# A fused embedding and mixture-of-experts kernel: routing by 16-column products, slot-pair turns for x5, expert units of 3, 2, 4 and 2 tiles

**Profile.** The page is one execution under the profiler, slowest core; times in us unless marked ns, Lnnn a source line. Parts: engine busy times, 40 slices in busy tenths (PEclk is TensorE's granted clock), DMA queues, the critical chain, the costliest instruction groups (busy, mean ns, idle before and its releaser), DMA issues.

```text
span 856.9 us, 16008 instructions
## 1 busy us (share of the span) xinstructions
PE 727.7 (85%) x4863; PEld 542.7 (63%) x4863; DVE 587.8 (69%) x2216; ACT 490.3 (57%) x923; POOL 436.1 (51%) x457
## 2 busy tenths in 40 slices
PE   4599999999983399735599999999999999999994
PEld 2367777776752266524377776777767777777773
DVE  2758899998886255656777777877778777765421
ACT  1356656565522266403367787667867678775652
POOL 4643448783655400265647666676666654222321
PEclk9599999999975599955589999999999999999998
DMA  7900000000000122200112221123202222022320
GB/s 238 358 22 12 8 15 22 23 18 4 4 4 3 44 88 88 62 20 8 23 37 56 62 62 25 40 62 63 61 12 54 61 63 56 14 54 61 62 61 13
DMA packets 49534, 43.69 MB, mean 51 GB/s; under 512 B 19962, under 2 KB 45066, under 8 KB 49066
## 3 DMA queue, kind: packets, MB, share of 16 engines
q1 hardware_dynamic: 40666, 36.33, 16.7%
q0 software_dynamic: 7200, 4.17, 2.4%
q10 hardware_dynamic: 1584, 2.18, 0.8%
HBM read 31.65 MB, written 13.47 MB: 53 GB/s over the span
## 4 chain that ended last, share of the span: by engine, by line
PE 45%; DVE 14%; ACT 9%; issue 7%; DMA 0%; DVEq 0%; POOL 0%; POOLq 0%; ACTq 0%
PE psum L521 9%; PE psum L1012 8%; PE psum L1013 6%; ACT scratch L607 3%; PE psum L1199 3%; PE psum L990 2%; PE psum L496 2%; ACT L607 2%; ACT L553 2%; PE psum L983 2%; PE psum L447 2%; DVE stats L1354 2%; PE psum L1181 1%; DVE xt L680 1%; DVE mv L1357 1%
## 5 line engine op out<-in xcount | busy, mean ns | idle before, releaser
L607 ACT ACTIVATE scratch<-psum,fb 128x584 f32<-128x584 f32 x256 | 177.3, 744 | 98.8 <-PE psum L1013 96.8
L422 POOL TENSOR_TENSOR prob<-prob,scratch 128x292 f32<-128x292 f32 x112 | 81.1, 724 | 151.7 <-DVE scratch L852 147.0
L521 PE MATMUL psum<-scratch,w_fw 128*64 128x292 f32 (+1 forms) x1024 | 143.0, 401 | 0.1
L382 POOL DMA_INDIRECT uu<-expert_out,slot_i x80 | 82.5, 1031 | 86.1 <-issue 76.2
L1012 PE MATMUL psum<-kh,fw_hi 128*128 128x292 f32 x352 | 105.9, 324 | 10.9 <-ACT scratch L607 10.8
L943 POOL DMA_INDIRECT slots_buf<-xt,slot_i x80 | 81.8, 1023 | 58.0 <-DVE slot_i L1594 36.4
L521 PEld LDWEIGHTS psum<-scratch,w_fw 128*64 128x64 f32 x1024 | 89.4, 136 | 27.6 <-DVE scratch L852 5.2
L1013 PE MATMUL psum<-kh,fw_lo 128*128 128x292 f32 x352 | 93.0, 291 | 0.0
L929 POOL DMA_INDIRECT emb<-in_table,w_ids x64 | 63.1, 986 | 55.4 <-DVE stats L1354 34.0
L1012 PEld LDWEIGHTS psum<-kh,fw_hi 128*128 128x128 f32 x352 | 67.0, 190 | 27.5 <-ACT scratch L607 16.0
L1256 ACT ACTIVATE prob<-psum 128x292 f32<-128x292 f32 (+1 forms) x160 | 54.8, 395 | 30.5 <-PE psum L1066 30.5
(11 more groups left out here) (262 smaller groups left out, 1698.2 us busy)
## 6 DMA issues: line engine op xcount, KB each, us to landing
X<-share_buf SPq DMA_DIRECT2D x16, 584.0 KB, 5.9
X<-share_buf SPq DMA_DIRECT2D x16, 512.0 KB, 7.7
slots_buf<-zeros SPq DMA_DIRECT2D x8, 352.0 KB
expert_out<-zeros SPq DMA_DIRECT2D x8, 352.0 KB, 4.4
X<-slots_buf SPq DMA_DIRECT2D x16, 128.0 KB, 2.0
expert_out<-X SPq DMA_DIRECT2D x16, 128.0 KB, 1.7
out<-H SPq DMA_DIRECT2D x16, 128.0 KB
X<-in_patches ACTq DMA_DIRECT2D x1, 1728.0 KB, 7.2
```

The lines of the kernel that those rows point to most:

```text
L382: pool.indirect_dma_start(yg[b % 2][0:rows, s, :], None, expert_out, bass.IndirectOffsetOnAxis(slot_i[0:rows, b, (s + 1) % SLOTS:(s + 1) % ...
L422: pool.tensor_tensor(total[b % 2][:, 0:RIGHT], total[b % 2][:, 0:RIGHT], part[m % PARTS], ALU.add).then_inc(sem("summed"), 1)
L521: last = pe.matmul(bank(6 + n % 2)[h * D:(h + 1) * D, 0:z], w["fw2"][:, e * J + j, :], hid[(J * n + j) % (J * UNITS)][:, h, 0:z], start=(j ...
L607: act.activation(hid[(J * n + j) % (J * UNITS)], both(2 + 2 * j), ACT.Gelu, bias=fb1[:, e * J + j:e * J + j + 1]).then_inc(sem("gelu"), 1)
```

**Old kernel.**

| what | value |
| --- | --- |
| time, median of 3 (lowest to highest) | 858.92 us (858.61 to 859.94) |
| the profiled execution: time, span | 858.71 us, 856.9 us |
| busy share of the span: PE, DVE, ACT, POOL | 85%, 69%, 57%, 51% |
| 482 to 700 us (second pass, steady): PE busy of 218 us, granted clock | 206.22 us, 1.00 |
| the router's products of two sequences in the chain of waits | at 509.22 and 536.11 us, 26.89 us apart |
| 353 to 417 us (from the last expert units to the first block 4 work): PE busy of 64 us | 31.85 us |
| granted clock in 353 to 385, 385 to 417, 417 to 450 us | 0.62, 0.50, 0.72 |
| VectorE's idle time before L626 at 291.60 us | 11.46 us, ended by POOL fw_lo L968 (4.51 us long) |
| first "up" product of the expert units (L1012) | 294.58 us; PE had waited 2.44 us for DVE qst L1606 |

**Reference program.**

```
h = concat([patches @ tok_W.T + b, table[x_txt] + pe])     # [16, 548, 64]
h = h + attention_block(layernorm(h))                      # relu attention, MLP of 128, layernorm
xn = layernorm(h)                                          # block 2: top-1 of 8 experts, capacity 1370
  buf[expert, place] = xn ; y = relu(buf @ w1 + b1) @ w2 + b2 ; h += y[expert, place] * prob
x = layernorm(h)                                           # block 3: 16 heads of 4, linear attention over the tokens
  h += gelu(((q @ (norm(k).T @ norm(v) / 548)) + x) @ Wp + bp) + x
x5 = layernorm(h) ; xn = layernorm(x5)                     # block 4: top-2 of 8 experts, every expert on every token
  logits = x5 @ Wr + br ; h += sum over the top 2 of share * (gelu(xe @ W1 + b1) @ W2 + b2)
```

**Change tried.**

- Router: the weight's high and low parts lie side by side in one tile of 16 columns; 5 products of 16 columns take the place of 10 of 8, and VectorE adds the two halves of the logits in an operation of its own.
- x5: turned in fp32 in slot pairs (3 turns for 5). ScalarE takes the high part out of PSUM on 64 partitions, once for each half, and VectorE subtracts it from PSUM into the other 64 partitions, in two operations where there was one.
- Expert units: 32 units of 3, 2, 4 and 2 tiles of each expert. The gathers of sequence 0 wait for 16 units (5 tiles of each expert), of sequence 1 for 24 (9 tiles), of sequence 2 for all 32.
- Image path: patches in three loads; products of the two halves of the sequences alternate, on two column halves of TensorE; the later steps go by halves too; an activation with Sqrt stands ahead.
- The split of fw1 in two parts stands in the lists of the first pass, its low part on VectorE and not on POOL.
- The lists' tables have other numbers, and single steps are moved by tables of their own. A store of an expert unit is issued 7 loads later, before 8.

```diff
-def in_order(stages, middle, squeeze, others=()):
+def in_order(stages, moved, others=()):
 
     plan = []
     for when, name in stages:
         for b in range(NB):
-            plan.append((middle + b * PERIOD + (when - middle) * squeeze.get(b, 1.0), len(plan), name, b))
+            plan.append((when + b * PERIOD + moved.get((name, b), 0), len(plan), name, b))
     for when, name, k in others:
-        plan.append((when, -1, name, k))
+        plan.append((when + moved.get((name, k), 0), -1, name, k))
     return [(name, b) for _, _, name, b in sorted(plan)]
...
+        wr_both = sb("wr_both", [P, 2 * E], F32R)
+        split["wr"] = (wr_both[:, 0:E], wr_both[:, E:2 * E])
...
+        B_START, B_STEP, B_READY = -17.25, 2, -66
...
-        B_STEPS = [(e, c) for c in range(0, ET, 4) for e in range(E)]
+        B_STEPS = [(e, c, t) for c, t in ((0, 3), (3, 2), (5, 4), (9, 2)) for e in range(E)]
         NU = len(B_STEPS)
-        FIRST_UNITS = 2 * E
+        NEEDED_UNITS = (2 * E, 3 * E, NU)
...
-                if b <= 1 and slots[0] == 0:
-                    stored(pool, (FIRST_UNITS, NU)[b])
+                if b < len(NEEDED_UNITS) and slots[0] == 0:
+                    stored(pool, NEEDED_UNITS[b])
...
-            def t5(b, h):
-                banks.take(pe, TURN2, sem("xs5"), 2 * b + h + 1)
+            def t5(b):
+                banks.take(pe, TURN2, sem("xs5"), 2 * (b + 1))
                 pe.wait_ge(sem("norm5"), (b + 1) * PER["norm5"])
-                turn_some(pe, hl5[b % 2], 1, range(h, SLOTS, 2)).then_inc(sem("t5"), 1)
-
-            def t5_even(b):
-                t5(b, 0)
-
-            def t5_odd(b):
-                t5(b, 1)
+                for k in range(2):
+                    pe.transpose(bank(1)[:, k * P:(k + 1) * P], x5[:, 2 * k:2 * k + 2, :].rearrange("p s c -> p (s c)"), ident[:])
+                pe.transpose(bank(1)[0:D, LEFT:RIGHT], x5[0:N_IMG, IMG, :], ident[0:N_IMG, 0:N_IMG]).then_inc(sem("t5"), 1)
 
             def route(b):
                 banks.take(pe, TURN2, sem("route_a"), b * PER["route_a"] + 1)
                 pe.wait_ge(sem("xs5"), 2 * (b + 1))
                 for s in range(SLOTS):
                     at0 = s % 2 * ODD + s // 2 * P
-                    for k in range(2):
-                        last = pe.matmul(bank(1)[:, s * E:(s + 1) * E], xs5[b % XS5][:, at0:at0 + P], split["wr"][k][:], start=(k == 0), stop=(k == 1))
+                    last = pe.matmul(bank(1)[:, s * 2 * E:(s + 1) * 2 * E], xs5[b % XS5][:, at0:at0 + P], wr_both[:], start=True, stop=True)
                 last.then_inc(sem("route_prod"), 1)
...
-            def high5(b):
-                act.wait_ge(sem("norm5"), b * PER["norm5"] + 4)
-                if b >= 2:
-                    act.wait_ge(sem("t5"), 2 * (b - 1))
-                act.activation(hl5[b % 2][:, :, 0:D].bitcast(F32R), x5, ACT.Identity).then_inc(sem("high5"), 1)
-
             def stack5(b, h):
-                act.wait_ge(sem("t5"), 2 * b + h + 1)
+                act.wait_ge(sem("t5"), b + 1)
                 if b >= XS5:
                     act.wait_ge(sem("up"), J * POS * (b - XS5 + 1))
                     act.wait_ge(sem("route_prod"), b - XS5 + 1)
-                z = SIDES[h]
-                act.activation(xs5[b % XS5][:, h * ODD:h * ODD + z], bank(1)[:, 0:z], ACT.Identity).then_inc(sem("xs5"), 1)
+                side, cols = slice(h * D, (h + 1) * D), slice(h * ODD, h * ODD + SIDES[h])
+                act.activation(xs5[b % XS5][side, cols], bank(1)[side, 0:SIDES[h]], ACT.Identity).then_inc(sem("high5"), 1)
...
-                    dve.wait_ge(sem("high5"), b)
+                    dve.wait_ge(sem("t5"), b)
                 st(dve.reciprocal(rs[:], sd1[b % 2][:]))
                 st(dve.tensor_tensor(zt[:], H[:, b], bc(mv2[b % 2][:, :, 0], D), ALU.subtract))
                 st.sync()
                 st(dve.tensor_tensor(ratio[b % 2][:], sd1[b % 2][:, 1, :], rs[:, 0, :], ALU.mult))
                 st(dve.tensor_tensor(x5, zt[:], bc(rs[:, 1, :], D), ALU.mult))
-
-            def low5(b):
-                st = Steps(dve, sem("norm5"), "norm5", b, 4)
-                dve.wait_ge(sem("high5"), b + 1)
-                h = hl5[b % 2]
-                st(dve.tensor_tensor(h[:, :, D:2 * D].bitcast(F32R), x5, h[:, :, 0:D], ALU.subtract))
                 st.close()
+
+            def low5(b, h):
+                dve.wait_ge(sem("high5"), 2 * b + h + 1)
+                side, other, cols = slice(h * D, (h + 1) * D), slice((1 - h) * D, (2 - h) * D), slice(h * ODD, h * ODD + SIDES[h])
+                high = xs5[b % XS5][side, cols].bitcast(F32)
+                dve.tensor_tensor(xs5[b % XS5][other, cols], bank(1)[side, 0:SIDES[h]], high, ALU.subtract).then_inc(sem("xs5"), 1)
+
+            def low5_even(b):
+                low5(b, 0)
+
+            def low5_odd(b):
+                low5(b, 1)
...
-                st(dve.tensor_tensor(lg[:], by_slot(1, E), bc(ratio[b % 2][:], E), ALU.mult))
+                st(dve.tensor_tensor(lg_pair[:], by_slot(1, 2 * E), bc(ratio[b % 2][:], 2 * E), ALU.mult))
+                st.sync()
+                st(dve.tensor_tensor(lg[:], lg_pair[:, :, 0:E], lg_pair[:, :, E:2 * E], ALU.add))
...
-                if u >= 2 * XL:
-                    store_unit(sp, u - 2 * XL)
-            for u in range(NU - 2 * XL, NU):
+                if u >= STORE_LAG:
+                    store_unit(sp, u - STORE_LAG)
+            for u in range(NU - STORE_LAG, NU):
...
-            pool.wait_ge(sem("high_w"), 2)
-            pool.tensor_tensor(split["fw1"][1][:], fw1, split["fw1"][0][:].bitcast(F32), ALU.subtract).then_inc(sem("low_w"), 1)
             pool_second(pool)
...
-            pe.wait_ge(sem("patches_in"), 64)
+            pe.wait_ge(sem("patches_in"), 48)
+            for k in range(KC):
+                if k % (KC // PATCH_LOADS) == 0:
+                    pe.wait_ge(sem(f"patches_in{k // (KC // PATCH_LOADS)}"), 16)
+                for h in range(2):
+                    last = pe.matmul(bank(h)[h * D:(h + 1) * D, 0:NB * N_IMG // 2], w["tok_w"][:, k, :], patches[:, k, h * NB * N_IMG // 2:(h + 1) * NB * N_IMG // 2],
+                                     start=(k == 0), stop=(k == KC - 1))
+                    if k == KC - 1:
+                        last.then_inc(sem(f"patch_prod{h}"), 1)
+
             for h in range(2):
-                for k in range(KC):
-                    last = pe.matmul(bank(h)[0:D, 0:NB * N_IMG // 2], w["tok_w"][:, k, :], patches[:, k, h * NB * N_IMG // 2:(h + 1) * NB * N_IMG // 2],
-                                     start=(k == 0), stop=(k == KC - 1))
-            last.then_inc(sem("patch_prod"), 1)
-
-            pe.wait_ge(sem("img_t"), 2)
-            for b in range(NB):
-                last = pe.transpose(bank(2 + b // 8)[0:N_IMG, (b % 8) * D:(b % 8 + 1) * D], img_t[:, b * N_IMG:(b + 1) * N_IMG], ident[0:D, 0:D])
-            last.then_inc(sem("img_turn"), 1)
+                pe.wait_ge(sem("img_t"), h + 1)
+                for b in range(8 * h, 8 * h + 8):
+                    last = pe.transpose(bank(2 + h)[0:N_IMG, (b % 8) * D:(b % 8 + 1) * D], img_t[:, b * N_IMG:(b + 1) * N_IMG], ident[0:D, 0:D])
+                last.then_inc(sem("img_turn"), 1)
...
-                    for h, (a, z) in enumerate(((0, LEFT), (LEFT, n))):
+                    for h, (a, z) in enumerate(((0, left(t)), (left(t), n))):
...
-                pe.transpose(bank(6 + u % 2)[:, 0:P], by[u % 2][:, 0:P], ident[:])
-                rows = P if c + 4 <= ET else D
-                pe.transpose(bank(6 + u % 2)[:, P:P + rows], by[u % 2][0:rows, P:2 * P], ident[0:rows, 0:rows]).then_inc(sem("b_back"), 1)
+                last = pe.transpose(bank(6 + u % 2)[:, 0:P], by[u % 2][:, 0:P], ident[:])
+                if t > 2:
+                    rows = P if t == 4 else D
+                    last = pe.transpose(bank(6 + u % 2)[:, P:P + rows], by[u % 2][0:rows, P:2 * P], ident[0:rows, 0:rows])
+                last.then_inc(sem("b_back"), 1)
...
-            act.dma_start(patches, i["patches"]).then_inc(sem("patches_in"), 16)
+            for q in range(PATCH_LOADS):
+                part_k = slice(q * KC // PATCH_LOADS, (q + 1) * KC // PATCH_LOADS)
+                act.dma_start(patches[:, part_k, :], i["patches"][:, part_k, :]).then_inc(sem(f"patches_in{q}"), 16)
             for n in EARLY[EARLY_BY_SP:]:
                 act.dma_start(w[n][:], i[n]).then_inc(sem("early_in"), 16)
             act.wait_ge(sem("zero_set"), 1)
-            act.wait_ge(sem("patch_prod"), 1)
+            act.activation(sd3[0][:, 0:1], eps_t[:, 0:1], ACT.Sqrt)
+            act.wait_ge(sem("patches_in"), 48)
             for h in range(2):
-                act.activation(img_t[:, h * NB * N_IMG // 2:(h + 1) * NB * N_IMG // 2], bank(h)[0:D, 0:NB * N_IMG // 2], ACT.Identity, bias=w["tok_b"][:]).then_inc(sem("img_t"), 1)
-            act.wait_ge(sem("img_turn"), 1)
```

(70 more changed lines are left out.)

99 lines of the change are left out of this document (54 added, 45 removed), and 3 rows, old and new, of the table PE_MOVED.

**Effect.** Change in run time: +1.7%.

The changed kernel takes 872.72 us (median of 8 runs, 870.41 to 876.19) against 858.71 us (median of 8) before: a ratio of 1.0169, 95% interval 1.0149 to 1.0189. It is 1.7% slower, where 2.5% faster was forecast. The profiled execution took 875.75 us, with a span of 873.6 us; it is one of the longer ones.

What follows compares the result with a forecast made beforehand. It took TensorE to bound the steady second pass (206.22 of 218 us busy). Terms -12 - 5 - 1 + 3 - 2 - 5 = -22 us gave 837 us, 8 times in 10 between 825 and 851.

Steps and rivals of the forecast that it cites:

- TensorE is the bound, so 0.9 us less work is 0.9 us less time: Steady second pass: half the router products and two fewer x5 turns save 0.9 us a sequence, -12 us over some 14.
- the added VectorE operations stay in its idle time: Steady second pass: VectorE, busy about three quarters of this stretch, takes the added operations in its idle time.
- The gap behind the expert units: Between expert units and block 3: gather after 9 of 11 tiles lets kv_b start sooner, -5 us; shorter x5 chain, -1.
- the price of 32 units: Expert units: units of 3, 2, 4 and 2 tiles take 69 us against 66 before, +3 us.
- The start: Image path: alternating halves, earlier loads and a table loaded ahead save 7 us, counted -5 as gathers share loaded DMA queues.
- the earlier units: Expert units: VectorE, free of POOL's fw_lo, starts them about 2 us sooner, -2 us.
- The rival named: 32 units at chain latency (80 us, +14), mixing stalls TensorE, router saving lost waiting for ACT: about 864 us; slower 0.05.
- a few us anywhere: New engine lists: may gain or lose a few us anywhere, which the rows can't tell; no term in the sum.

**Why the prediction was wrong.**

**The main cause of the 14 us loss.** It is POOL's new list of the second pass, and it costs 14 us or a little more. With the x5 part undone (its high and low parts taken out of SBUF ahead of five turns, as before), putting POOL's list back took the kernel from 863.1 to 849.0 us. With the x5 part kept, but its high and low parts early in the lists, the same took it from 872.8 to 858.7 us. Set against the kernel before as it ran beside each, these steps are 15.5 and 16.3 us. With the x5 part at its own place in the change, POOL's list was not put back. The second cause is the x5 part, 9 to 10 us: with it undone the changed kernel took 863.1 us for 872.7, and with POOL's old list 849.0 for 858.7. The new lists of the other engines cost 3 more (849.0 to 845.7 us). What is left of the change takes 845.7 us, 13.4 less than the kernel before beside it. By the distances from the kernel before, undoing one thing after another goes from 14.0 us above (the change) over 5.4 above (x5 undone) and 10.1 below (POOL's list too) to 13.4 below (all lists of the second pass).

What in POOL's list does it is read from the timelines and was not run alone: the new list puts one sum of an expert's result, which waits for VectorE, ahead of three gathers that wait for nothing.

**How POOL slows a pass that TensorE was to bound.** The work of a sequence runs in a loop: VectorE mixes a later sequence's rows and weighs experts, POOL sums, limits and raises the second share, VectorE routes on with that share and weighs, POOL sums, gathers and masks, VectorE mixes. The longest loop sets the interval between sequences, whatever TensorE's work is. The trace shows this loop closed in the changed kernel with the x5 part undone: from 529 to 700 us its chain of waits has no TensorE in it, and POOL's second share (L431) stands in it once a sequence, 28.0 us apart:

```profile
...
602.04 1.21 POOL ex L431
...
630.08 1.21 POOL ex L431
...
658.12 1.21 POOL ex L431
...
```

In the changed kernel itself POOL idled 3.91 us for VectorE's weighing ahead of the gathers and needed 17.9 us from the second share to the end of the mask. The kernel before idled as long (4.25 us), but with three gathers already issued, and needed 15.3; with the x5 part undone and POOL's list of before it was 14.6. In the changed kernel the x5 part adds a second loop. Its chain of waits passes from VectorE's low parts (L784) over the router, mixing and weighing to POOL's sums, limits and second share (L431), and over the second route and block 3 to the low parts of the next sequence, 28.7 us later:

```profile
...
563.64 0.45 DVE kh L784
...
577.27 1.22 POOL ex L431
...
592.30 0.45 DVE kh L784
...
```

That two loops of nearly one length stand side by side fits a run in which only the high and low parts were moved early: the wait it aimed at went, and the time stayed (872.8 us). The Trainium skill (PSUM — Partial Sum Buffer, "Engine vs sequencer instructions") states that the queues of ScalarE, VectorE and GpSimd are strictly first in, first out; the trace agrees: the gathers, free of any wait, start 0.17 us behind the sum, not ahead of it.

**Step "TensorE is the bound, so 0.9 us less work is 0.9 us less time" (-12 us).** This is the step that failed. The work did go, and its size was right: in the timelines ten narrow products run 1.16 us (563.45 to 564.61) and five wide ones 0.69 (565.38 to 566.07), five turns 1.00 us (in two groups) and three 0.59, together the 0.9 us forecast. But less work was not less time. With the wide products alone in the old kernel it took 3 us less (ratio 0.9964), and even there a sequence of the steady pass took 27.0 us for 27.1. TensorE's share of 206 in 218 us, 95% busy, left only 5% until another loop set the pace, and the change lengthened two such loops. Where the wide products stood beside POOL's old list and the new lists of the other engines, x5 undone, a sequence took 26.6 us. In the changed kernel a sequence took 28.9 us for 27.1, and from the first router logits to those of sequence 14 it was +24 us (397.7 for 373.4) for the -12 forecast.

**Step "the added VectorE operations stay in its idle time".** Wrong in kind. The busy time added was small: two operations of 0.45 and 0.44 us for one of 0.48, and 0.2 us for the logits. What cost time is where they stand. Before, both parts were made ahead of the turns, and turn, copy and product ran on TensorE and ScalarE alone. After, VectorE has to come in between ScalarE's copy and TensorE's product, in a list where it also has a later sequence to serve. With that part alone (and the wide products) in the old lists the kernel took 900.0 us, with TensorE waiting 1.8 us for VectorE ahead of the router's products in each sequence. Placed early in VectorE's list it no longer held up the router; with POOL's list put back too, TensorE then waited 1.1 us a sequence for another VectorE step behind it. A place without a cost was not found here; that none exists is not shown.

**The half clock.** The granted clock in the steady pass (479 to 772 us) was 0.95, so TensorE stood at 1.2 GHz for about a tenth of it. That looks like a cause: 29 us at half speed. It is mostly a companion. With unused transposes in TensorE's waits the clock was 1.00 and the kernel took 869.8 us, 3 us less, and only 1 us less by the distances from the kernel before; with the low parts early in the lists it was 1.00 too and the kernel took 872.8 us, no less than the change.

**The gap behind the expert units (-5 and -1), and the price of 32 units (+3).** The mechanism of both was right, the sizes were not. kv_b of the first sequence, VectorE's bias step of block 3 at the end of the gap, came 15.0 us after VectorE's last expert copy before (360.22 to 375.24) and 5.6 us after it in the changed kernel (362.77 to 368.32), -9.5 us. The units took 65.6 us from the first up product to that copy before (294.58 to 360.22) and 71.8 after (290.94 to 362.77), +6.2. A unit of 2 tiles was well guessed, 1.52 us for 1.6, one of 4 tiles a little long, 2.73 for 2.9 (330.19 to 332.92). What was left out is that the first sequence's mixing moved from the gap into the units: the chain of waits goes through it there, from 353.29 to 355.74 us. Both together are -3.3 us for the -3 of the sum, by luck: each missed by some 3 us, in opposite directions.

**The start (-5) and the earlier units (-2).** Alternating halves, earlier loads and a table loaded ahead, and VectorE freed of POOL's split of fw1: the mechanism was right and the sizes were too large. The first text addition came 7.9 us earlier, the second 4.7, and the last turn of the first pass 2.7; the first up product of the expert units came 3.6 us earlier in all, so 2.7 + 0.9 for the 7 counted. The prediction counted 2 us less for gathers that share loaded DMA queues. In the trace they have a queue of their own, but they did hold back what the image path let go: POOL issues one every 1.25 us, and the last of the second sequence, issued at 17.88 us, is waited for until 22.72. The Trainium skill (ScalarE: Activation LUTs, "What ACT_TABLE_LOAD costs") has about 1283 ns for a table load; the trace agrees, 1.28 us, and the load moved from 17.05 us, behind the patch products, to 8.25 us, beside them.

**The rival named.** Slower through units at the latency of their chain (80 us for the 32 units, 864 us in all) was not what came; the units took 71.8. The last clause of it, that the router's saving goes into waits, was the right one, but for VectorE and POOL and not for ScalarE, and it had no price of its own. New lists on four engines were passed over as "a few us anywhere"; with the x5 part undone they were worth 17 us (863.1 to 845.7), or 19 by the distances from the kernel before.

**What to carry to other kernels.**

An engine that is 95% busy is a bound with a margin of 5% at most: before taking work off it, follow the loop from one iteration's step to the same step of the next through every engine, and see how much shorter than the interval it is. On an engine with a fixed list, put what waits for nothing ahead of what waits for another engine, and look at the order of the least busy engine too; POOL was busy 60% of the steady pass, and its order was the largest part of the loss. Splitting one operation into two cost little here, 0.4 us of VectorE; moving it between two steps of other engines cost more than the work it saved.

**What the runs showed of the hardware.**

- The granted clock did not follow TensorE's total idle time. From 479 to 772 us it was 1.00 in the kernel with the low parts early, with TensorE busy 255.4 of 293 us, and 0.95 in the changed kernel, with 266.4 us busy. The two kernels differ in the order of their lists alone; why the clock fell in the one and not in the other was not tried.
- In a row of router products one of 16 columns takes no longer than one of 8: those of 8 start 0.11 us apart (563.58, 563.69, 563.81 us), and so do those of 16 in the kernel with the low parts early, where five run 0.62 us in a row (ten of 8 run 1.16).
- In the changed kernel, units of 2 tiles in the chain of the expert stage came 1.5 us apart at best, those of 3 every 2.47 us and those of 4 every 2.73 us at their slowest. The down products of 3 tiles, in sides of 256 and 128 columns, take 1.01 us on the chain, as those of 4 tiles with two sides of 256 do; those of 2 tiles, with two sides of 128, take 0.59.
